# Reordered first loads with one signal each, a first layer norm split into four tiles and twelve, and tile 0's maximum scores spread over the query projections

**Trace summary.** How to read it: one execution, slowest core, us unless ns; L and a number is a source line. 1 busy time by engine, 2 the same in 40 slices (tenths; PEclk the granted TensorE clock), 3 DMA queues, 4 the chain that set the end, 5 groups by cost and what they waited for, 6 DMA issues and landing times.

```text
span 1652.7 us, 26375 instructions
## 1 busy us (share of the span) xinstructions
PE 1360.6 (82%) x9414; PEld 844.5 (51%) x9415; DVE 903.0 (55%) x1766; ACT 468.4 (28%) x949; POOL 462.6 (28%) x339
## 2 busy tenths in 40 slices
PE   4899999968993999999997688999887416999980
PEld 3466566645662455555554355555554314666650
DVE  3566666628557000000000879999999686555546
ACT  2233333321210222222222133333333102344330
POOL 1000000010002111111111136666665315555540
PEclk9899999958995999999999699999999557999995
DMA  8100000003017000000001700000000501222226
GB/s 275 35 19 18 27 18 18 10 1 122 20 43 244 26 26 22 22 25 25 22 22 53 250 11 20 21 21 18 18 9 1 184 11 35 80 79 76 79 71 192
DMA packets 62536, 93.92 MB, mean 57 GB/s; under 512 B 6688, under 2 KB 43496, under 8 KB 62496
## 3 DMA queue, kind: packets, MB, share of 16 engines
q1 hardware_dynamic: 53184, 67.94, 12.9%
q0 software_dynamic: 9312, 25.44, 5.1%
HBM read 75.72 MB, written 17.63 MB: 56 GB/s over the span
## 4 chain that ended last, share of the span: by engine, by line
PE 65%; DVE 16%; issue 8%; ACT 3%; DMA 3%; POOL 3%; SPq 2%; DVEq 0%; POOLq 0%; ACTq 0%
PE PS L1512 7%; PE PS L1524 7%; PE PS L1673 7%; PE PS L1553 7%; PE PS L1240 4%; DVE head_max L1114 4%; PE PS L1454 3%; PE PS L1292 3%; PE PS L1229 3%; PE PS L1602 3%; PE PS L1313 2%; DVE work L1092 2%; PE PS L1445 2%; PE PS L1306 2%; PE PS L1358 2%
## 5 line engine op out<-in xcount | busy, mean ns | idle before, releaser
L425 POOL TENSOR_TENSOR arena<-arena,head_sum 121x1600 f32<-121x1600 f32 (+1 forms) x48 | 171.4, 3571 | 147.8 <-DVE head_sum L1098 147.8
L355 POOL DMA_INDIRECT work<-tokens,token_of_row x97 | 94.3, 972 | 270.6 <-PE PS L1499 257.8
L756 DVE TENSOR_REDUCE neg_max<-PS 100x2 f32<-100x722 f32 x128 | 116.0, 908 | 71.3 <-PE PS L1292 68.8
L1027 DVE TENSOR_TENSOR work<-work,PS 128x512 f32<-128x512 f32 x32 | 22.0, 688 | 234.4 <-PE PS L1524 234.4
L362 POOL DMA_INDIRECT pairs_y<-work,pair_of_row x97 | 95.8, 988 | 142.9 <-ACT work L586 142.0
L1512 PE MATMUL PS<-arena,work 128*128 x516 | 130.5, 385 | 0.0
L1673 PE MATMUL PS<-arena,work 128*128 x260 | 123.9, 598 | 0.0
L346 POOL TENSOR_TENSOR arena<-arena,consts 128x200 f32<-128x200 f32 x64 | 45.9, 737 | 276.5 <-PE PS L1313 269.8
L1524 PE MATMUL PS<-arena,work 128*128 x256 | 122.3, 599 | 0.0
L1229 PE MATMUL PS<-arena 128*128 128x361 f32 x256 | 96.1, 511 | 28.1 <-DMA arena<-in_ctx_t 27.4
L1553 PE MATMUL PS<-arena,work 128*128 x256 | 115.1, 592 | 0.0
(11 more groups left out here) (220 smaller groups left out, 2489.2 us busy)
## 6 DMA issues: line engine op xcount, KB each, us to landing
arena<-in_L_ffn_w SPq DMA_DIRECT2D x40, 512.0 KB, 8.8
arena<-in_ctx_t SPq DMA_DIRECT2D x32, 361.0 KB, 3.0
arena<-in_L_ffn_wg SPq DMA_DIRECT2D x8, 1024.0 KB, 8.0
arena<-pairs_y SPq DMA_DIRECT2D x8, 800.0 KB
arena<-in_L_ffn_w SPq DMA_DIRECT2D x16, 256.0 KB, 9.1
tokens<-arena SPq DMA_DIRECT2D x8, 400.0 KB
work<-pairs_y SPq DMA_DIRECT2D x16, 200.0 KB
arena<-in_L_xattn_w SPq DMA_DIRECT2D x2, 1024.0 KB, 12.3
```

The source lines that it names most:

```text
L425: nc.gpsimd.tensor_tensor(e, e, r.to_broadcast([kn, H, TQ]), ALU.mult).then_inc(sem("p_done1"), 1)
L756: nc.vector.tensor_reduce(NMX4[0:TQ, 2 * (a % 2):2 * (a % 2) + 2, a // 2], PS[0:TQ, 2 * (a % 2):2 * (a % 2) + 2, 0:NK], axis=AX.X, op=ALU. ...
```

**Timings so far.**

| what | value |
|---|---|
| median of three runs | 1652.07 us (1651.38 to 1652.73) |
| the profiled execution, own time | 1654.51 us |
| its span | 1652.7 us |
| mean granted TensorE clock | 0.911 |
| TensorE busy over the span | 1360.6 us (82%) |
| VectorE / ScalarE / GpSimd busy | 903.0 / 468.4 / 462.6 us |
| one maximum reduction of two heads (line 756), mean | 0.908 us |
| granted clock 57 to 64 us | 0.58 |
| DMA share of the 16 engines, 25.1 to 43.7 us | 1.01 |

**Reference program.**

```python
x = x + jnp.tanh(g_xattn[0]) * _L0_xattn_ref(_layernorm(x, axis=-1), ctx_1024, ...)
x = x + jnp.tanh(g_ffn[0])   * _L0_ffn_ref(_layernorm(x, axis=-1), ...)      # top 2 of 8 experts
x = x + jnp.tanh(g_xattn[1]) * _L1_xattn_ref(_layernorm(x, axis=-1), ctx_1024, ctx_1024, ...)
x = x + jnp.tanh(g_ffn[1])   * _L1_ffn_ref(x, ...)                           # top 4 of 16 experts

# _L0_xattn_ref: x is (16, 100, 256), memory is (16, 361, 256), 16 heads of 16
Q = (tgt @ wq + bq); K = (memory @ wk + bk); V = (memory @ wv + bv)          # split into heads
scores = jnp.einsum('bhtd,bhsd->bhts', Q, K) * scale
attn = jax.nn.softmax(scores, axis=-1)
out = layer_norm(tgt + (attn @ V) @ wo + bo); out = layer_norm(out + relu(out @ w1 + b1) @ w2 + b2)
```

**Modification.** The loads are issued in another order with a semaphore for each of the first ones; x of tiles 4 to 15 comes after the constants, context 0, the key, query and value weights and the value bias. The norm is made for tiles 0 to 3 alone, then for the other 12 together. TensorE waits only for the key weights and context 0 before the key projection, projects group 0's queries ahead of the values, and computes tile 0's maximum scores in single steps between the transposes and query projections of groups 1 to 3. Two semaphores per layer become one that counts on in some places of the routers, and the GpSimd count `ln_rstd` is one higher from there on.

```diff
@@ sync engine: loads
-            for q in range(NQ):
+            def x_in(q):
                 t = slice(q * QUAD, (q + 1) * QUAD)
                 load(X[0:TQ, t, :], a["x"][t].rearrange("b p d -> p b d"), f"in_x{q}")
+            x_in(0)
             load(CST[:], a["consts"], "in_const")
+            ctx_tile(0, 0, "in_ct0")
+            wload(WK, a["L0_xattn_wk"], "in_wk", KD)
+            load(TG[:], a["gates"].partition_broadcast(P), "in_gates")
             load(COLS[:], a["cols"], "in_cols")
-            load(TG[:], a["gates"].partition_broadcast(P), "in_gates")
-            for i, n in enumerate(["wq", "wk", "wv", "wo"]):
-                wload([WQ, WK, WV, WO][i], a["L0_xattn_" + n], "in_w4", KD)
-            ctx_tile(0, 0, "in_ct0")
+            wload(WQ, a["L0_xattn_wq"], "in_wq", KD)
+            wload(WV, a["L0_xattn_wv"], "in_wv", KD)
+            load(BC[0], a["L0_xattn_bv"].partition_broadcast(P), "in_bv")
+            for q in range(1, NQ):
+                x_in(q)
             ctx_tile(1, 1, "in_ct1")
-            for i, n in enumerate(["bv", "bo", "g1", "be1", "b2", "g2", "be2"]):
-                load(BC[i], a["L0_xattn_" + n].partition_broadcast(P), "in_bc")
+            wload(WO, a["L0_xattn_wo"], "in_wo", KD)
+            for i, n in enumerate(["bo", "g1", "be1", "b2", "g2", "be2"]):
+                load(BC[i + 1], a["L0_xattn_" + n].partition_broadcast(P), "in_bc")
@@ GpSimd
-            rstd(1)
+            rstd(1, 0, QUAD)
+            rstd(2, QUAD, NT - QUAD)
             first_blockdiags(0)
@@ ScalarE
-            attn_start(0, 0)
+            for m in range(KD):
+                k_evac(0, 0, 0, m, 4 + m)
+            for g in range(NQ):
+                for c in range(KD):
+                    t_evac(0, g, c, 4 + c if g else c)
+                for m in range(KD):
+                    q_evac(0, g, m, 6 + m if g else 2 + m)
@@ VectorE
-            dve.wait_ge(sem("in_const"), 16)
...
-            for t in range(NT):
-                if t % QUAD == 0:
-                    dve.wait_ge(sem(f"in_x{t // QUAD}"), 16)
-                stats(t, X)
+            for q in range(NQ):
+                dve.wait_ge(sem(f"in_x{q}"), 16)
+                for t in range(q * QUAD, (q + 1) * QUAD):
+                    stats(t, X)
+                if q == 0:
+                    dve.wait_ge(sem("bn_done"), QUAD)
+                    dve.wait_ge(sem("in_const"), 16)
+                    variance(0, QUAD)
+                    dve.wait_ge(sem("ln_rstd"), 1)
+                    apply(0, X)
             dve.wait_ge(sem("bn_done"), NT)
-            variance(0, NT)
-            dve.wait_ge(sem("ln_rstd"), 1)
-            apply(0, X)
-            dve.wait_ge(sem("in_bc"), 16 * 7)
+            variance(QUAD, NT - QUAD)
+            dve.wait_ge(sem("in_bv"), 16)
             dve.wait_ge(sem("vp_filled"), 2)
             for c, bank in enumerate((6, 7, 4)):
                 v_evac0(0, 0, c, bank)
-            for q in range(1, NQ):
-                apply(q, X)
+            dve.wait_ge(sem("ln_rstd"), 2)
+            apply(1, X)
...
             for a in range(8):
                 a_max(0, a)
+                if a in (1, 3):
+                    apply(2 + a // 2, X)
             max_parts(0, ch0)
+            dve.wait_ge(sem("in_bc"), 16 * 6)
@@ TensorE
-            pe.wait_ge(sem("in_w4"), 16 * 4)
+            def q_part(g, m):
+                if m == 0:
+                    pe.wait_ge(sem("tr_evac"), 2 * (g + 1))
+                if g > 1:
+                    pe.wait_ge(sem("q_evac0"), 2 * g + m - 1)
+                for k in range(KD):
+                    ins = mm(PS[:, 6 + m if g else 2 + m, 0:N4], WQ[:, k, m * P:(m + 1) * P],
+                             UT[:, k, g * N4:(g + 1) * N4], start=(k == 0), stop=(k == KD - 1))
+                ins.then_inc(sem("q_done0"), 1)
+            pe.wait_ge(sem("in_wk"), 16)
             pe.wait_ge(sem("in_ct0"), 16)
-            attn_start(0, 0, lambda g: g + 1)
+            for m in range(KD):
+                k_proj(0, 0, m, 4 + m)
+            transposes(0, U, "ln_out", lambda g: g + 1, [0], 0, 4)
+            pe.wait_ge(sem("in_wq"), 16)
+            q_part(0, 0)
+            q_part(0, 1)
+            pe.wait_ge(sem("in_wv"), 16)
+            for c in range(2):
+                v_proj(0, 0, c, 6 + c)
+            pe.wait_ge(sem("k_evac0"), 1)
+            v_proj(0, 0, 2, 4)
...
+            def a_one(x):
+                a_half(0, x, x > 1)
+                for i in range(2):
+                    a_head(0, x, i)
+            a_one(0)
+            a_one(1)
+            pe.wait_ge(sem("k_evac0"), 2)
+            pe.wait_ge(sem("v_evac0"), 3)
+            for g in range(1, NQ):
+                transposes(0, U, "ln_out", lambda g: g + 1, [g], 4, 2)
+                a_one(2 * g)
+                q_part(g, 0)
+                a_one(2 * g + 1)
+                q_part(g, 1)
+            pe.wait_ge(sem("in_wo"), 16)
+            pe.wait_ge(sem("q_evac0"), 2 * NQ)
             pe.wait_ge(sem("in_ct1"), 16)
             k_proj(0, 1, 0)
             pe.wait_ge(sem("idb_ready"), 1)
             pe.wait_ge(sem("onb_ready"), 1)
-            for x in range(0, 8, 2):
-                a_round(0, 0, x, x > 1)
             attn0(0, 0, True, False, True, 32)
```

More of the change, by code:

```diff
@@ L278, in _ @@
             expert0(3, [2])
-            sp.wait_ge(sem("logit_done0"), 1)
+            sp.wait_ge(sem("logit_done"), 1)
             expert0(E0 - 2)
@@ L381, in tile_codes @@
             def tile_codes(l, top, nb):
-                pool.wait_ge(sem(f"block_code{l}"), 1)
+                pool.wait_ge(sem("block_code"), l + 1)
                 _, pb, eq = pair_codes(l, top, nb)
@@ L402, in _ @@
                     blockdiag(0, 2 * r + h + 2, h, True)
-            rstd(2)
+            rstd(3)
             pool.wait_ge(sem("wo_added0"), NT)
@@ L407, in _ @@
             for q in range(NQ):
-                rstd(3 + 2 * q, q * QUAD, QUAD)
                 rstd(4 + 2 * q, q * QUAD, QUAD)
+                rstd(5 + 2 * q, q * QUAD, QUAD)
             tile_codes(0, TOP0, NB0)
@@ L415, in _ @@
             for q in range(NQ):
-                rstd(11 + q, q * QUAD, QUAD)
+                rstd(12 + q, q * QUAD, QUAD)
             def head_weights(b, par, wait, more):
@@ L434, in _ @@
             head_weights(NT - 1, 1, False, False)
-            rstd(11 + NQ)
-            pool.wait_ge(sem("ln_var"), 12 + NQ)
+            rstd(12 + NQ)
+            pool.wait_ge(sem("ln_var"), 13 + NQ)
             v = MV[0:TQ, :, 1]
@@ L472, in o_evac, with q_evac @@
                 nc.scalar.activation(dst, src, ACT.Identity).then_inc(sem(f"o_evac{l}"), 1)
-            def q_evac(l, g, m):
+            def q_evac(l, g, m, bank=None):
                 act.wait_ge(sem(f"q_done{l}"), 2 * g + m + 1)
                 c = (0 if l == 0 else 12) + m
-                nc.scalar.activation(QT[:, m, g * N4:(g + 1) * N4], PS[:, 4 + (2 * g + m) % 4, 0:N4], ACT.Identity,
+                nc.scalar.activation(QT[:, m, g * N4:(g + 1) * N4], PS[:, bank or 4 + (2 * g + m) % 4, 0:N4], ACT.Identity,
                                      bias=COLS[:, c:c + 1]).then_inc(sem(f"q_evac{l}"), 1)
@@ L560, in gate_exp @@
             def gate_exp(l, top):
-                act.wait_ge(sem(f"top_ready{l}"), 1)
-                nc.scalar.activation(GATE[0:TQ, 0:top], GATE[0:TQ, 0:top], ACT.Exp).then_inc(sem(f"gate_exp{l}"), 1)
+                act.wait_ge(sem("top_ready"), l + 1)
+                nc.scalar.activation(GATE[0:TQ, 0:top], GATE[0:TQ, 0:top], ACT.Exp).then_inc(sem("gate_exp"), 1)
             gate_exp(0, TOP0)
             def partition_code(l, top, nb):
-                act.wait_ge(sem(f"block_code{l}"), 1)
+                act.wait_ge(sem("block_code"), l + 1)
                 _, pb, eq = pair_codes(l, top, nb)
                 nc.scalar.activation(pb[0:TQ, :, 0, :], eq[0:TQ], ACT.Identity,
-                                     scale=CST[0:TQ, C_PART:C_PART + 1]).then_inc(sem(f"part_code{l}"), 1)
+                                     scale=CST[0:TQ, C_PART:C_PART + 1]).then_inc(sem("part_code"), 1)
             partition_code(0, TOP0, NB0)
@@ L839, in _ @@
             wo_add0(NT - 1, 1)
-            norm(2 * NT, 2, U, BC[2], BC[3])
+            norm(2 * NT, 3, U, BC[2], BC[3])
             def three_parts(br, w):
@@ L871, in _ @@
                 variance(q * QUAD, QUAD)
-                dve.wait_ge(sem("ln_rstd"), 3 + 2 * q)
+                dve.wait_ge(sem("ln_rstd"), 4 + 2 * q)
                 apply(q, U, BC[5], BC[6])
@@ L880, in _ @@
                 variance(q * QUAD, QUAD)
-                dve.wait_ge(sem("ln_rstd"), 4 + 2 * q)
+                dve.wait_ge(sem("ln_rstd"), 5 + 2 * q)
                 apply(q, X)
@@ L892, in route @@
                 dve.wait_ge(sem("in_gw"), 16 * 4)
-                dve.wait_ge(sem(f"logit_done{l}"), 1)
+                dve.wait_ge(sem("logit_done"), l + 1)
```

(40 more changed lines are left out.)

**Predicted.** The start was taken as bound by loads, the rest as unchanged; the first maximum transpose 12.5 us earlier, less 1.5 us for the slow clock, gave a net gain of 11 us: 1641 us, range 1634 to 1649.

**After the run.** Run time stayed within half a per cent, down by 0.43%.

| | before | after |
|---|---|---|
| median of 20 runs each | 1652.86 us | 1647.17 us |
| lowest to highest | 1642.42 to 1657.81 us | 1634.24 to 1651.49 us |
| ratio after / before, 95% interval | | 0.9957 (0.9940 to 0.9973) |
| a second comparison, beside the last experiments | 1651.97 us (22 runs) | 1645.34 us (12 runs), ratio 0.9941 (0.9916 to 0.9967) |
| span of the profiled execution | 1652.7 us | 1644.0 us |

The change makes the kernel 0.3 to 0.6% faster: 5.7 us by the medians, 7.2 us by the means (1652.3 and 1645.1 us), as the ratio has it. TensorE starts 9.8 us earlier, but the first maximum transpose, where the attention loop proper begins, moves by only 3.7 us. Matched by their order, the vector instructions of the loop then run 4.0 to 4.1 us ahead from 74 us to 330 us; the profiled pair ends 8.7 us apart.

The account below looks back on a forecast made before the run.

Parts of the forecast that it names:

- the forecast 12.5: First maximum transpose of tile 0: to move from 56.26 us to about 43.8, 12.5 us earlier, before charging the slow clock.
- The start: Key projection on TensorE: only about 1.3 MB must land before it, so it begins at 8 to 9 us, before 17.74.
- x of tiles 4 to 15 ... lands near 17.5: Loads: this x, now the tail of about 3.1 MB, lands near 17.5 us, where context 0 landed before.
- Second group's transposes at 24.2 us: TensorE: after statistics 1.3 us, variance chain 1.5, twelve-column power under 2.93 and norming 1.4, they start there instead of 29.56.
- Keys, group 0, values and the first two score steps fill the gap before.: TensorE before the second group's transposes: this work was to fill the time until they start near 24.2 us.
- Three groups in 16.8 us at full clock, 1.5 us for the low clock: Groups 1 to 3: 5.6 us each for transposes, projections and two score steps; slow clock on TensorE work charged 1.5 us.
- The sum: First maximum transpose at about 43.8 us: second group near 24.2, three groups 16.8, key projection 1.5, tile 1's first scores 1.2.
- The strongest way to slower: Low clock moves onto TensorE's loops; two more 16 us periods at 0.57 cost about 14 us, ending near 1655; slower: chance 0.05.

**Why the range held the time and the gain fell short.**

The forecast was 1641 us, a gain of 11 us, in the range 1634 to 1649; measured were 1647.17 us and 5.7 us (7.2 us by the means). The main cause of the measured gain is the interleaving of the score steps with the query projections. With the loads and the split norm but the scores behind the projections the kernel took 1653.72 us, as before (ratio 1.0009, 0.9982 to 1.0035); with the interleaving and the split norm on the old load order it took 1647.00 us (ratio 0.9972, 0.9948 to 0.9996), where the whole change took 1647.17 us (0.9957, 0.9940 to 0.9973). The early start of 9.8 us was spent on a TensorE gap of 5.97 us and, behind it, a half clock over the group of tiles 4 to 7.

That the time lies in the range is in part luck. At the first maximum transpose 3.7 us of the forecast 12.5 had come, and in the traces the attention loop runs 4.1 us ahead; the median is 1.8 us inside the upper bound. The rest of the measured gain arises in stretches that the change does not touch, and its cause is open.

- **The start, forecast at 8 to 9 us.** Right: the key projection began at 7.96 us.
- **"x of tiles 4 to 15 ... lands near 17.5".** It was waited for until 19.39. I had put the bytes ahead of it over the old pace. A bias row issued at 11.90, behind all of x, landed at 17.05, ahead of the last x, so later loads took a share of the engines. The Trainium skill, "DMA: Bandwidth & Descriptors", section "Why a DMA increments its semaphore by 16 and not by 1", says that a load over 100 partitions is spread over 10 of the 16 engines and one over 128 over all 16. The trace agrees in so far as the three groups of 400 KB came 2.8 and 2.5 us apart, about 150 GB/s, while the queues moved 240 to 350.
- **Second group's transposes at 24.2 us.** It was 27.08: 1.9 us from the late x, 0.8 us because norming the four tiles took 2.18 us instead of 1.38, while GpSimd was making the block-diagonal queries (the next four tiles, with GpSimd idle, took 1.37 us).
- **"Keys, group 0, values and the first two score steps fill the gap before."** This step failed, and through the clock it carries most of the miss. The work was too short: keys, group 0 and values ended at 19.18 us, and the two score steps are 0.87 us at full clock, so that even with transposes at 24.2 us some 4 us would have stayed empty. It was also late: the steps need the block-diagonal queries, which GpSimd makes only after the power for twelve tiles, so the idle time, 19.18 to 25.15 us, came ahead of them. That order alone does not make the gap: with all scores behind the projections TensorE idled 6.67 us before the second group's transposes. What shortened it was the norm in steps of 4, 4 and 8 tiles, with the block-diagonal queries ahead of the last power: no gap over 1.98 us, and the second group at 20.53 us.
- **Three groups in 16.8 us at full clock, 1.5 us for the low clock.** The per-group cost at full clock was right (5.8 and 5.6 us measured for 5.6 forecast). But the second group took 10.2 us at a granted clock of 0.50. I had let the low clock fall somewhere later and charged 1.5 us; it fell right behind the gap. With six extra matmuls in the gap, whose results nothing reads, the clock stayed at 1.00 and the maximum transpose came at 46.76 us, against 52.01 for the change beside it: 5.25 us. By 325 us it was 6.9 us, as a second low stretch of 3.4 us in the attention loop did not come either. The Trainium skill, "TensorE: Matmul & The Clock Gate", section "What's actually happening", says that the lower of two clocks is the default and that activity lifts it. The traces agree on the fall: it came inside the gap in all three traces that have one of over 5 us, and stayed away from the groups where the gap was filled. A long gap is not its only cause: before, it fell at 49.2 us, in the score stage, where TensorE waited for a reduction at each step, and with the norm in steps of 4, 4 and 8 tiles it fell for 3.4 us at 29.6 us, behind a gap of 1.98 us. On the lift the traces show a delay: behind the gap the clock stayed at 0.50 for 13.2 us with TensorE busy for 12.76 of them.
- **The sum.** Forecast for the first maximum transpose: 43.8 us. Measured: 52.54. Of the 8.7 us, about 2.9 are the late second group, 4.8 the three groups (21.6 for 16.8) and 1.1 the steps after them, which had waits of 0.73 and 0.85 us between them.
- **The strongest way to slower** named the right mechanism, low clock moved onto TensorE's work. It priced two more periods of 16 us at 14 us; one came, over the second group, which cost 5.25 us at the maximum transpose and did not lose the gain.

Two things stay open. The 5.25 us of the low clock are shown on the path to the attention loop, in single traces; between the medians of the kernels with and without the six matmuls (1642.96 and 1645.34 us, 11 and 12 runs) 2.4 us are seen, with ratios to before of 0.9949 (0.9921 to 0.9976) and 0.9941 (0.9916 to 0.9967), so that nothing is shown at the end; the ratios even lie the other way round. And norming in steps of 4, 4 and 8 tiles brought the transpose to 44.82 us and the median to 1644.08 us (ratio 0.9931, 0.9903 to 0.9960), which overlaps the change's 0.9957 (0.9940 to 0.9973). Measured together, its twelve runs average 1640.5 us against 1646.9 for the old load order with the scores interleaved, so an early start without the long gap seems to pay at the end too, though chance may have a part in it: five of the twelve runs, against two, are of a faster group described below. The change itself was not among the kernels of that comparison.

**What to carry to other kernels.**

An earlier start is worth what the slowest later input allows: draw the new arrival time of the load that was moved back, and follow it through every in-order engine, also through work that does not need it but stands behind it in program order. Price a TensorE gap as the gap plus the work that then runs at half clock; in this kernel 6 us idle cost 5 us more afterwards. When two changes are made together, take each alone: here the interleaving carried the gain, and the reordered loads gave nothing measurable while the gap behind them stayed open. Once it was filled, the attention loop ran 11.5 us ahead of before, against 7.1 us with the old load order.

**What the runs showed of the hardware.**

- **The low clock outlasts its cause.** Behind the gap it stayed at 0.50 for 13.2 us with TensorE busy for 12.76 of them. A second trace of the same kernel has 13.46 of 13.9 us.
- **The granted clock before the first reading is no reading.** The first clock record after lies at 11.0 us, and the windows show 1.00 before it. That 1.00 is doubtful: with both kernels the first key projection ran its 361-column instructions 0.5 to 0.6 us apart (8 in 4.18 us after, 8 in 4.72 us before), while the kernel after ran four of them for tile 1 in 1.45 us at 49.43 us, at a granted clock of 1.00.
- **The runs of one kernel fall into two groups.** Some runs of a kernel are about 10 us below the others. Of the 22 runs of before in the second comparison, five took 1641 to 1646 us at a mean granted clock of 0.915 to 0.920, and the rest 1650 to 1657 us at 0.906 to 0.911. One place for it may be the end of the first attention. Windows of the kernel before:

```profile
336.00:381.00 45.00, 28.64 (x197) 19.06 (x192) 17.28 (x34) 8.31 (x13) 5.29 (x2) 0.51 0.08 22
```

and of the kernel with norms of 4, 4 and 8, whose profiled execution was of the lower group (1634.09 us):

```profile
320.00:340.20 20.20, 14.26 (x223) 9.94 (x222) 5.29 (x14) 7.55 (x11) 0.00 (x0) 1.00 0.01 2
340.20:360.70 20.50, 7.89 (x19) 4.54 (x20) 15.17 (x28) 1.60 (x3) 5.28 (x2) 0.50 0.19 56
```

In the first the low clock covers 44 us, the last steps of the attention among them; in the second it begins after them and lasts 20.5 us, and that kernel's lead over before grew there by 9 us (11.9 at 325 us, 20.9 at 385 us), in a stretch that no edit touches. The two traces are of two kernels; no pair from the two groups of one kernel is at hand, so that this stretch divides the groups is not shown. But single traces of this program can differ there by more than the change gives, and a local reading of the touched stage says more than the difference of two spans.
